# Attention with one float32r stack in place of two bfloat16 stacks, before a routed feed-forward layer

## The chip, the cores and the metric

The kernel runs on one core of a Trainium2 chip (trn2). The metric is the device time of one execution in microseconds (us); three executions were timed, and one more was taken by the hardware profiler. TensorE (PE in the rows) multiplies matrices, VectorE (DVE), ScalarE (ACT) and GpSimd (POOL) work on elements, and SyncE (SP) issues the transfers (DMA).

## The reference

Input x is 4 sequences of 1,024 tokens with 128 features in float32. There are 16 heads of 8 features. Cut to what matters:

```python
x = x + attention(layernorm(x))     # q, k with rotary factors; softmax over 1024 keys; per head hd = 8
#   scores = q @ k.T / sqrt(8);  attn = softmax(scores);  ctx = attn @ v;  out = ctx @ Wo.T
x = x + ffn(layernorm(x))           # expert_id = argmax(x @ wr + br) of 8 experts;
#   y = gelu(x @ w1[e] + b1[e]) @ w2[e] + b2[e], only the chosen expert's y counts
```

The router's argmax makes the kernel keep nearly all 24 bits of float32 in the attention.

## The kernel before

It has four stages. **project_inputs** (L187) normalizes the 4 batches, makes q and k with their rotary factors (`qk_rot`) and cuts each number into three bfloat16 pieces: the rounded value (DVE, L320), the rounded rest (POOL makes the rest at L283, ACT the piece at L358) and the rest of that (POOL, L287). They go to DRAM (`q_parts`, `k_parts`, L255), v goes to `v_ones` with a column of ones. **attend** (L395) is the attention. **route** and **expert_ffn** follow, and the change does not touch them.

Attention runs over 16 iterations (4 batches by 4 groups of 4 heads). A product of two 8-feature vectors in float32 is had by stacking the pieces along the partitions: each row of the stack is one piece of one feature of q against one piece of k. There are two stacks for each iteration. The *max* stack (`max_q`, `max_k`, 56 rows, held twice, in partitions 0 to 55 and 64 to 119) makes score tiles with queries on the partitions. DVE takes the maximum of each query over its 1,024 keys from them, and its negative is transposed, cut into pieces by POOL, written to DRAM and read back by SP as three more rows (`store_shift`, L448). The *exp* stack (`exp_q`, `exp_k`, 72 rows of products and these 3 of the shift against ones, 75 rows) makes the tiles again with keys on the partitions and the maximum already subtracted. ACT takes their exponential (`probs`), and PE multiplies it with v (`o_ps`).

An iteration has 16 steps. In each, PE's instructions stand in this order (L638 to L651): the product with v of the step (`probs_v`, 4 heads side by side in four groups of 32 output partitions; float32, so that 8 matmul records appear), two score tiles of the exp stack, two *max pairs* of the next iteration (`max_pair`: two 512-key halves, one in each copy of the rows), two more score tiles. Score tiles run 7 ahead of the product with v (`LEAD`) and go round 3 PSUM banks (`SBANKS`), so that tile n waits until the exponential of tile n-3 has been read out (L620). Max pairs go round two buffers (`m_ps`), so that pair u waits for DVE's maximum of pair u-2 (L601). In a step, ACT has 4 exponentials (L578) and DVE 2 maxima of 128 x 1024 (L542). The last iteration has no max pairs. Ahead of the first iteration stand 32 max pairs alone (L654), since there is nothing to run beside them.

SP loads the stacks of the iterations to come (`load_max_stacks`, `load_exp_stacks`, L122 and L133, 24 or 8 rows each transfer) when their buffers are free. In project_inputs it loads the first max stack between the stores of batch 1 and batch 2 (L268), and DVE's cast of batch 3 waits until the pieces of batch 2 have been stored (L319). A block ends for all engines together: attend begins when project_inputs has issued its last store.

## Time and profile before

| what | us |
|---|---|
| three timed runs | 1031.65, 1037.68, 1037.88 (median 1037.68) |
| profiled execution, its own time | 1033.67 |
| span of its instructions | 1030.7 |

The span is 3.0 us under the execution's own time. Time is counted from the span's start. In the views, a matmul record lasts from its start to its modelled end, so that records of matmuls that follow each other overlap; the distance from start to start is what a matmul costs the engine. PEld is the load of the weights, the operand that stays in the array. "x4" counts the instructions in a row.

### The profile page before, as it was taken

Reading aid. Unit: us, or ns where it says so; the run is one execution under the profiler, and the core shown is the slowest. Engines: PE = TensorE matmul, PEld = TensorE weight load, DVE = VectorE, ACT = ScalarE, POOL = GpSimd, SP = SyncE. Lnnn points to the kernel's source line nnn. Section 1 sums busy time; section 2 is a strip of 40 time slices with the busy share of each in tenths; the row PEclk is TensorE's granted clock in tenths of the full one; section 3 lists DMA queues with packets and bytes.
Section 4 is the critical chain, followed back from the end, with each engine's and each line's share of the span. In section 5 each row is a group of like instructions: output and inputs, shape, how many; then the busy total and the mean of one; then the engine's idle time right before and its main releaser. Section 6 shows DMA issues by size and latency. Waiting matters only on the chain. (4 is left out here: it accounts for less than half of the span.)

```text
span 1030.7 us, 20019 instructions
## 1 busy us (share of the span) xinstructions
PE 898.4 (87%) x5185; PEld 297.0 (29%) x5186; DVE 795.6 (77%) x1174; ACT 635.9 (62%) x1212; POOL 153.5 (15%) x274
## 2 busy tenths in 40 slices
PE   4735899999999999999999999999987487369996
PEld 2410122222222222222222222222214476236664
DVE  6929799999999999999999999999901466636664
ACT  1220488888888888888888888888884011023331
POOL 4650000000000000000000000000000143314444
PEclk9765699999999999999999999999997666579999
DMA  4555132241332522414224133252334842322221
GB/s 112 181 168 177 46 97 78 81 124 56 103 96 62 134 60 87 116 54 122 76 80 126 52 104 94 63 134 55 92 119 132 290 135 89 81 51 74 67 68 33
DMA packets 62173, 102.24 MB, mean 99 GB/s; under 512 B 19915, under 2 KB 40782, under 8 KB 55905
## 3 DMA queue, kind: packets, MB, share of 16 engines
q1 hardware_dynamic: 58752, 95.06, 32.4%
q0 software_dynamic: 2816, 6.32, 1.8%
q10 hardware_dynamic: 576, 0.53, 0.2%
q8 instruction: 13, 0.21, 0.1%
q14 instruction: 16, 0.12, 0.0%
HBM read 76.55 MB, written 25.84 MB: 99 GB/s over the span
## 5 line engine op out<-in xcount | busy, mean ns | idle before, releaser
L542 DVE TENSOR_REDUCE neg_max<-m_ps 128x1 f32<-128x1024 f32 x512 | 601.6, 1219 | 59.9 <-PE m_ps L604 58.8
L578 ACT ACTIVATE probs<-s_ps 128x512 f32<-128x512 f32 x1024 | 553.9, 597 | 137.6 <-PE s_ps L623 132.9
L623 PE MATMUL s_ps<-exp_q,exp_k 75*128 75x512 bf16 x1024 | 311.7, 386 | 3.6 <-ACT probs L578 3.6
L634 PE MATMUL o_ps<-probs,v_sb 128*9 128x512 f32 x2048 | 268.6, 596 | 0.9 <-ACT probs L578 0.7
L604 PE MATMUL m_ps<-max_k,max_q 56*128 56x512 bf16 x1024 | 170.9, 398 | 30.2 <-DVE neg_max L542 16.4
L623 PEld LDWEIGHTS s_ps<-exp_q,exp_k 75*128 75x128 bf16 x1024 | 60.3, 97 | 291.0 <-ACT probs L578 288.9
L517 POOL TENSOR_TENSOR neg_pieces<-neg_t,zero_row 128x32 bf16<-128x32 f32 x32 | 8.1, 252 | 632.3 <-DVE neg_t L548 632.3
L604 PEld LDWEIGHTS m_ps<-max_k,max_q 56*128 56x128 bf16 x1024 | 48.8, 93 | 181.1 <-issue 114.9
L1175 DVE TENSOR_TENSOR pre<-h_ps,b_sb 128x512 f32<-128x512 f32 x40 | 27.7, 692 | 46.6 <-PE h_ps L1229 46.6
L634 PEld LDWEIGHTS o_ps<-probs,v_sb 128*9 128x9 f32 x2048 | 30.4, 88 | 106.4 <-ACT probs L578 90.1
L1208 ACT COPY x_t<-xt_ps 128x128 f32<-128x128 f32 x40 | 10.6, 266 | 72.8 <-PE xt_ps L1237 72.8
L1229 PE MATMUL h_ps<-w_sb,x_t 128*128 x80 | 46.5, 664 | 8.2 <-issue 5.8
L1158 POOL DMA_INDIRECT out<-final,row_res x40 | 39.9, 998 | 20.9 <-POOL gate_pool L1155 16.5
L1255 PE MATMUL y_ps<-w_sb,hid_t 128*128 x320 | 42.5, 276 | 0.3 <-issue 0.2
L381 PE MATMUL qk_ps<-xn_t,wqk_sb 128*128 128x512 f32 x32 | 25.9, 985 | 15.4 <-ACT xn_t L347 15.4
L1255 PEld LDWEIGHTS y_ps<-w_sb,hid_t 128*128 128x128 f32 x320 | 38.9, 192 | 0.7 <-issue 0.7
L975 PE MATMUL ct_ps<-ident_sb,raw 128*128 128x128 f32 x128 | 27.0, 399 | 13.6 <-DMA raw<-ctx_raw 9.9
L1215 ACT ACTIVATE hid<-pre 128x512 f32<-128x512 f32 x40 | 25.2, 630 | 21.6 <-DVE pre L1175 21.6
L799 POOL DMA_INDIRECT sorted_rows<-rows,slot x32 | 31.2, 976 | 9.0 <-issue 8.1
L975 PEld LDWEIGHTS ct_ps<-ident_sb,raw 128*128 128x128 f32 x128 | 25.8, 220 | 14.8 <-DMA raw<-ctx_raw 10.2
L812 DVE CAST before_sb<-before_f 128x256 bf16<-128x256 f32 x1 | 0.3, 294 | 37.9 <-PEq L403 37.9
L355 ACT COPY v_stage<-v_ps 128x128 f32<-128x128 f32 x32 | 5.8, 304 | 36.4 <-PE v_ps L387 23.0
(117 smaller groups left out, 497.7 us busy)
## 6 DMA issues: line engine op xcount, KB each, us to landing
max_q<-q_parts SPq DMA_DIRECT2D x68, 192.0 KB
max_k<-k_parts SPq DMA_DIRECT2D x68, 192.0 KB
exp_q<-q_parts SPq DMA_DIRECT2D x48, 192.0 KB
exp_k<-k_parts SPq DMA_DIRECT2D x48, 192.0 KB
ctx_raw<-ctx_sb SPq DMA_DIRECT2D x32, 256.0 KB, 3.3
raw<-ctx_raw SPq DMA_DIRECT2D x8, 1024.0 KB, 6.3
q_parts<-qk_pieces SPq DMA_DIRECT2D x4, 768.0 KB, 3.6
k_parts<-qk_pieces SPq DMA_DIRECT2D x4, 768.0 KB, 3.6
```

The source lines that it names most:

```text
L381: last = nc.tensor.matmul(qk_ps[:, t, h * HALF:(h + 1) * HALF], wqk_sb[:, t, :], xn_t[:, h * HALF:(h + 1) * HALF], start=True, stop=True)
L542: nc.vector.tensor_reduce(neg_max[:, hf, col:col + 1], m_ps[u % 2][:], mybir.AxisListType.XY, ALU.max, negate=True).then_inc(m_free, 1)
L578: nc.scalar.activation(probs[t % 2][:, j, :], s_ps[s_bank(par, n)][:], ACT.Exp, scale=QK_SCALE).then_inc(exp_done, 1)
L604: last = nc.tensor.matmul(m_ps[u % 2][:, kh, :], max_q[par][rows, j, qc * P:(qc + 1) * P], max_k[par][rows, j, kh * HALF:(kh + 1) * HALF], ...
L623: nc.tensor.matmul(s_ps[s_bank(par, n)][:], exp_k[par][0:SCORE_ROWS, j, kc * P:(kc + 1) * P], exp_q[par][0:SCORE_ROWS, j, hf * HALF:(hf + ...
L634: last = nc.tensor.matmul(o_ps[j * QUAD:j * QUAD + VW, :], v_sb[par][:, kc, j, :], probs[t % 2][:, j, :], start=(kc == 0), stop=(kc == TIL ...
L799: nc.gpsimd.indirect_dma_start(sorted_rows, bass.IndirectOffsetOnAxis(ap=slot[h][:, c:c + 1], axis=0), rows[h][:, c, :], None).then_inc(se ...
L975: last = nc.tensor.transpose(ct_ps[:, c * NG + g, :], raw[h][:, g, c * P:(c + 1) * P], ident_sb[:])
L1158: nc.gpsimd.indirect_dma_start(out, bass.IndirectOffsetOnAxis(ap=token, axis=0), final[p][:], None, bounds_check=B * S - 1, oob_is_err=Fal ...
L1175: nc.vector.tensor_tensor(pre[p % 2][:], h_ps[p % 2][:], b1_sb[:, bass.ds(e, 1), :].rearrange("p o f -> p (o f)"), ALU.add).then_inc(pre_r ...
L1229: nc.tensor.matmul(h_ps[p % 2][:], x_t[p][:], w1_sb[:, bass.ds(e, 1), :].rearrange("p o f -> p (o f)"), start=True, stop=True).then_inc(h_ ...
L1255: last = nc.tensor.matmul(y_ps[p % 2][:, 0:D], hid_t[p % 2][:, f, :], w2_sb[:, bass.ds(e, 1), f, :].rearrange("p o d -> p (o d)"), start=( ...
```

## The change

The number of pieces falls from 3 to 2: `qk_hi` keeps the upper 12 significant bits (a bitwise and with 0xFFFFF000 on DVE) and `qk_lo` is the rest (POOL), both stored as float32. The matmuls of maxima and scores read them as float32r (the trace of before has no float32r matmul; its float32 matmuls appear as two records each). 2 x 2 pieces x 8 features are 32 rows of products. One stack serves both purposes: 64 rows for each head, heads 0 and 2 of a group in partitions 0 to 63, heads 1 and 3 in 64 to 127. Rows 32 to 61 are zeros on the side of q and ones on that of k, rows 62 and 63 take the shift. A maximum reads rows 0 to 61, a score all 64. There are three such stacks in turn (`q_st`, `k_st`, `v_sb`), loaded two iterations ahead. The shift has two float32 pieces, made by multiplying with 4097 and subtracting (4 POOL instructions for a half, as before), stored by 2 transfers in place of 3 and read back by 2 in place of 1. ACT's cast of the second piece goes away. The order of PE's instructions in a step changes too.

```diff
-PIECES = 3
+PIECES = 2
 PRODUCTS = PIECES * PIECES * HD
-SCORE_ROWS = PRODUCTS + PIECES
-MAX_ROWS = (2 * PIECES + 1) * HD
+MAX_ROWS = 64 - PIECES
+SCORE_ROWS = MAX_ROWS + PIECES
+HI_MASK = 0xFFFFF000
+SPLIT = 4097.0
+PAIRS = G // 2
+STACKS = 3
 NTILES = B * TILES
 QK_SCALE = 1.0 / float(np.sqrt(HD))
...
+PARTS = 16 * PIECES
+STACK_LOAD = 16 * 9
+
+
+def load_stack(sp, q_parts, k_parts, v_ones, i, q_dst, k_dst, v_dst, done):
+
+    for jj in range(2):
+        for a in range(PIECES):
+            row = 64 * jj + a * PIECES * HD
+            rows = slice(row, row + PIECES * HD)
+            q_src = q_parts[a, bass.ds(i, 1), jj].rearrange("o c pr s -> c o (pr s)").to_broadcast([HD, PIECES, PAIRS * S])
+            sp.dma_start(q_dst[rows].rearrange("p pr s -> p (pr s)"), q_src).then_inc(done, 16)
+            k_src = k_parts[:, bass.ds(i, 1), jj].rearrange("b o c pr s -> (o c) b (pr s)")
+            sp.dma_start(k_dst[rows].rearrange("p pr s -> p (pr s)"), k_src).then_inc(done, 16)
+    sp.dma_start(v_dst[:].rearrange("p c j w -> p (c j w)"),
+                 v_ones[bass.ds(i, 1)].rearrange("o p f -> (o p) f")).then_inc(done, 16)
 
...
+            sp.wait_ge(v_out, 16)
+            for i in range(2):
+                load_stack(sp, q_parts, k_parts, v_ones, i, q_st[i], k_st[i], v_sb[i], stack_in[i])
...
-                    pool.wait_ge(piece0_done, 2 * b + t + 1)
-
-                    pool.wait_ge(piece2_done, 2 * b)
-                    nc.gpsimd.tensor_tensor(qk_rest[:, t, :], qk_rot[:, t, :], qk_pieces[:, 0, t, :],
-                                            ALU.subtract).then_inc(rest_done, 1)
-                for t in range(2):
-                    pool.wait_ge(piece1_done, 2 * b + t + 1)
-                    nc.gpsimd.tensor_tensor(qk_pieces[:, 2, t, :], qk_rest[:, t, :], qk_pieces[:, 1, t, :],
-                                            ALU.subtract).then_inc(piece2_done, 1)
+                    pool.wait_ge(hi_done, 2 * b + t + 1)
+
+                    pool.wait_ge(parts_out[t], b * PARTS)
+                    nc.gpsimd.tensor_tensor(qk_lo[:, t, :], qk_rot[:, t, :], qk_hi[:, t, :],
+                                            ALU.subtract).then_inc(lo_done, 1)
 
 
 
             pool.wait_ge(ones_set, 1)
-            for n, exp_k in enumerate(stacks[3]):
-                nc.gpsimd.memset(exp_k[64:96, :, :], 1.0).then_inc(shift_ones, 1)
-                pool.wait_ge(shift_ones, n + 1)
+            def shift_start(tiles, value, before):
+
+                for n in range(2 * len(tiles)):
+                    row = 64 * (n % 2) + PRODUCTS
+                    nc.gpsimd.memset(tiles[n // 2][row:row + QUAD, :, :], value).then_inc(shift_set, 1)
+                    pool.wait_ge(shift_set, before + n + 1)
+
+            shift_start(q_st[0:1], 0.0, 0)
+            shift_start(k_st, 1.0, 2)
             batch(0)
+            pool.wait_ge(lo_done, 2)
+            shift_start(q_st[1:], 0.0, 8)
...
-                    nc.vector.tensor_copy(qk_pieces[:, 0, t, :], qk_rot[:, t, :]).then_inc(piece0_done, 1)
+                    nc.vector.tensor_scalar(qk_hi[:, t, :].bitcast(U32), qk_rot[:, t, :].bitcast(U32), HI_MASK, None,
+                                            ALU.bitwise_and).then_inc(hi_done, 1)
...
-                for t in range(2):
-                    act.wait_ge(rest_done, 2 * b + t + 1)
-                    nc.scalar.copy(qk_pieces[:, 1, t, :], qk_rest[:, t, :]).then_inc(piece1_done, 1)
...
+            for jj in range(2):
+                row = 64 * jj + MAX_ROWS
+                src = shift_rows[hf, :, 0:16].rearrange("a (pr jj c) q -> jj a pr (c q)", pr=PAIRS, jj=2)[jj]
+                sp.dma_start(q_st[r][row:row + PIECES, :, hf * HALF:(hf + 1) * HALF], src).then_inc(shift_in[hf], 16)
...
-            load_exp_stacks(sp, q_parts, k_parts, 0, exp_q[0], exp_k[0], exp_in[0])
-            sp.dma_start(v_sb[0][:].rearrange("p c j w -> p (c j w)"), v_ones[0]).then_inc(exp_in[0], VLOAD)
-            load_max_stacks(sp, q_parts, k_parts, 1, max_q[1], max_k[1], max_in[1])
             store_shift(sp, 0, 0, 0)
 
-            def iteration(i, par, last=False):
-                store_shift(sp, i, 1, par)
-                if not last:
-
-                    sp.wait_ge(m_free, 2 * M_HALF * (i + 1))
-                    load_max_stacks(sp, q_parts, k_parts, (i + 2) % NIT, max_q[par], max_k[par], max_in[par])
-
-                    if not (isinstance(i, int) and i == 0):
+            def iteration(i, r, first=False, loads=True, last=False):
+                store_shift(sp, i, 1, r)
+                if loads:
+
+                    n = (r + 2) % STACKS
+                    if not first:
                         sp.wait_ge(pv_done, STEPS * i)
-                    load_exp_stacks(sp, q_parts, k_parts, i + 1, exp_q[1 - par], exp_k[1 - par], exp_in[1 - par])
-                    sp.dma_start(v_sb[1 - par][:].rearrange("p c j w -> p (c j w)"),
-                                 v_ones[bass.ds(i + 1, 1)].rearrange("o p f -> (o p) f")).then_inc(exp_in[1 - par], VLOAD)
+                    load_stack(sp, q_parts, k_parts, v_ones, i + 2, q_st[n], k_st[n], v_sb[n], stack_in[n])
 
...
-            def max_pair(m, par, hf, u, prev=True):
+            def max_half(m, r, hf, u, kh, prev=True):
 
                 qc, j = 4 * hf + u // G, u % G
-                if prev or u >= 2:
+                if kh == 0 and (prev or u >= 2):
 
                     pe.wait_ge(m_free, 2 * M_HALF * m + M_HALF * hf + u - 1)
-                for kh in range(2):
-                    rows = slice(64 * kh, 64 * kh + MAX_ROWS)
-                    last = nc.tensor.matmul(m_ps[u % 2][:, kh, :], max_q[par][rows, j, qc * P:(qc + 1) * P],
-                                            max_k[par][rows, j, kh * HALF:(kh + 1) * HALF], start=True, stop=True)
-                last.then_inc(m_ready, 1)
-
-            def score_tile(i, par, n):
+                rows = slice(64 * (j % 2), 64 * (j % 2) + MAX_ROWS)
+                inst = nc.tensor.matmul(m_ps[u % 2][:, kh, :], q_st[r][rows, j // 2, qc * P:(qc + 1) * P].bitcast(F32R),
+                                        k_st[r][rows, j // 2, kh * HALF:(kh + 1) * HALF].bitcast(F32R),
+                                        start=True, stop=True)
+                if kh == 1:
+                    inst.then_inc(m_ready, 1)
+
+            def score_tile(i, r, n):
 
                 if n >= TILES_PER_IT:
-                    i, par, n = i + 1, 1 - par, n - TILES_PER_IT
+                    i, r, n = i + 1, (r + 1) % STACKS, n - TILES_PER_IT
                 if n == 0:
-
-                    pe.wait_ge(exp_in[par], (i + (2 - par)) * ((EXP_LOAD + VLOAD) // 2))
                     pe.wait_ge(shift_in[0], SHIFT_LOAD * (i + 1))
                 if n == TILES_PER_IT // 2:
                     pe.wait_ge(shift_in[1], SHIFT_LOAD * (i + 1))
                 if not (isinstance(i, int) and i == 0 and n < SBANKS):
 
-                    pe.wait_ge(exp_done, s_last_user(i, par, n))
+                    pe.wait_ge(exp_done, TILES_PER_IT * i + n + 1 - SBANKS)
                 t, j = n // G, n % G
                 hf, kc = t // TILES, t % TILES
-                nc.tensor.matmul(s_ps[s_bank(par, n)][:], exp_k[par][0:SCORE_ROWS, j, kc * P:(kc + 1) * P],
-                                 exp_q[par][0:SCORE_ROWS, j, hf * HALF:(hf + 1) * HALF],
+                rows = slice(64 * (j % 2), 64 * (j % 2) + SCORE_ROWS)
+                nc.tensor.matmul(s_ps[s_bank(r, n)][:], k_st[r][rows, j // 2, kc * P:(kc + 1) * P].bitcast(F32R),
+                                 q_st[r][rows, j // 2, hf * HALF:(hf + 1) * HALF].bitcast(F32R),
                                  start=True, stop=True).then_inc(s_ready, 1)
 
-            def probs_v(i, par, t, first):
+            def probs_v(i, r, t, first):
                 pe.wait_ge(exp_done, TILES_PER_IT * i + G * (t + 1))
                 if t % TILES == 0 and not (first and t == 0):
 
                     pe.wait_ge(ctx_copied, 2 * i + t // TILES)
                 kc = t % TILES
                 for j in range(G):
-                    last = nc.tensor.matmul(o_ps[j * QUAD:j * QUAD + VW, :], v_sb[par][:, kc, j, :],
+                    last = nc.tensor.matmul(o_ps[j * QUAD:j * QUAD + VW, :], v_sb[r][:, kc, j, :],
                                             probs[t % 2][:, j, :], start=(kc == 0), stop=(kc == TILES - 1))
                 last.then_inc(pv_done, 1)
 
-            def iteration(i, par, first=False, last=False):
+            def iteration(i, r, loaded, first=False, last=False):
+                nxt = (r + 1) % STACKS
                 for t in range(STEPS):
-                    hf = t // TILES
-                    probs_v(i, par, t, first)
-                    for k in range(G):
+                    hf, u = t // TILES, 2 * (t % TILES)
+                    probs_v(i, r, t, first)
+
+                    def score(k):
                         n = G * t + LEAD + k
                         if not (last and n >= TILES_PER_IT):
-                            score_tile(i, par, n)
-                        if k == 1 and not last:
-                            if t == 0:
-
-                                pe.wait_ge(max_in[1 - par], (i + 2 + par) * (MAX_LOAD // 2))
-                            for u in range(2):
-                                max_pair(i + 1, 1 - par, hf, 2 * (t % TILES) + u)
-
-            pe.wait_ge(max_in[0], MAX_LOAD)
-            for u in range(2 * M_HALF):
-                max_pair(0, 0, u // M_HALF, u % M_HALF, prev=u >= M_HALF)
+                            score_tile(i, r, n)
+
+                    def top(n, kh):
+                        if not last:
+                            if t == 0 and n == 0 and kh == 0:
+
+                                pe.wait_ge(stack_in[nxt], STACK_LOAD * loaded)
+                            max_half(i + 1, nxt, hf, u + n, kh)
+
+                    top(0, 0)
+                    score(0)
+                    top(0, 1)
+                    score(1)
+                    score(2)
+                    top(1, 0)
+                    top(1, 1)
+                    score(3)
+
+            pe.wait_ge(stack_in[0], STACK_LOAD)
+            for hf in range(2):
+                for u in range(0, M_HALF, 2):
+                    for kh in range(2):
+                        for n in range(2):
+                            max_half(0, 0, hf, u + n, kh, prev=hf > 0)
             for n in range(LEAD):
                 score_tile(0, 0, n)
```

PE in a step of iteration 0 before (`o_ps` is the product with v, `s_ps` scores, `m_ps` maxima):

```order
L634 MATMUL o_ps<-probs0,v_sb0 9x512 x4
L623 MATMUL s_ps1<-exp_q0,exp_k0 128x512
L623 MATMUL s_ps2<-exp_q0,exp_k0 128x512
L604 MATMUL m_ps0<-max_k1,max_q1 128x512 x2
L604 MATMUL m_ps1<-max_k1,max_q1 128x512 x2
```

The same step in the changed kernel, whole, to the next product with v:

```order
L609 MATMUL o_ps<-probs0,v_sb0 9x512 x4
L578 MATMUL m_ps0<-k_st1,q_st1 128x512
L598 MATMUL s_ps1<-q_st0,k_st0 128x512
L578 MATMUL m_ps0<-k_st1,q_st1 128x512
L598 MATMUL s_ps2<-q_st0,k_st0 128x512
L598 MATMUL s_ps0<-q_st0,k_st0 128x512
L578 MATMUL m_ps1<-k_st1,q_st1 128x512 x2
L598 MATMUL s_ps1<-q_st0,k_st0 128x512
L609 MATMUL o_ps<-probs1,v_sb0 9x512 x4
```

The maxima's halves have moved between the scores. By `score_tile` and `max_half`, the partitions that the eight matmuls read are, in this order: 0-61, 64-127, 0-61, 0-63, 64-127, 64-125, 64-125, 0-63.

PE ahead of the first iteration (32 max pairs), before:

```order
L604 MATMUL m_ps0<-max_k0,max_q0 128x512 x2
L604 MATMUL m_ps1<-max_k0,max_q0 128x512 x2
L604 MATMUL m_ps0<-max_k0,max_q0 128x512 x2
L604 MATMUL m_ps1<-max_k0,max_q0 128x512 x2
```

and in the changed kernel:

```order
L578 MATMUL m_ps0<-k_st0,q_st0 128x512
L578 MATMUL m_ps1<-k_st0,q_st0 128x512
L578 MATMUL m_ps0<-k_st0,q_st0 128x512
L578 MATMUL m_ps1<-k_st0,q_st0 128x512
```

The second half of a maximum into `m_ps0` now stands behind the first half of one into `m_ps1`.

POOL at the start of project_inputs, before:

```order
L275 MEMSET v_stage 128x128
L294 MEMSET exp_k 32x4096 x2
L283 ISA
L283 TENSOR_TENSOR qk_rest<-qk_rot,qk_pieces 128x1024 x2
L287 TENSOR_TENSOR qk_pieces<-qk_rest,qk_pieces 128x1024 x2
```

and in the changed kernel:

```order
L251 MEMSET v_stage 128x128
L269 MEMSET q_st 32x2048 x2
L269 MEMSET k_st 32x2048 x6
L259 ISA
L259 TENSOR_TENSOR qk_lo<-qk_rot,qk_hi 128x1024 x2
L269 MEMSET q_st 32x2048 x4
```

There are 12 memsets in place of 2 (8 of them ahead of batch 0), and 2 tensor operations for a batch in place of 4.

## Rows read from the trace of the kernel before

**Rows 1.** The page's busy time of each engine over the whole span

```profile
PE 898.4 (87%) x5185; PEld 297.0 (29%) x5186; DVE 795.6 (77%) x1174; ACT 635.9 (62%) x1212; POOL 153.5 (15%) x274
```

**Rows 2.** The page's costliest group: busy us, mean ns; idle before it and its releaser

```profile
L542 DVE TENSOR_REDUCE neg_max<-m_ps 128x1 f32<-128x1024 f32 x512 | 601.6, 1219 | 59.9 <-PE m_ps L604 58.8
```

**Rows 3.** Busy time by stage: project, first maxima, a middle iteration, the last, the rest

```profile
0.00:78.20 78.20, 37.88 (x130) 21.69 (x133) 47.63 (x145) 19.50 (x50) 41.34 (x24) 0.81 0.49 156
78.20:117.00 38.80, 22.43 (x71) 3.92 (x71) 37.26 (x36) 3.90 (x7) 2.04 (x9) 0.50 0.37 114
369.60:411.50 41.90, 41.88 (x257) 8.56 (x257) 38.04 (x35) 35.46 (x67) 1.99 (x8) 1.00 0.31 90
746.70:782.30 35.60, 31.13 (x181) 6.22 (x182) 1.89 (x3) 31.34 (x61) 0.99 (x4) 1.00 0.27 86
```

Columns: stretch, its length, busy us (instructions) of PE, PEld, DVE, ACT and POOL, granted TensorE clock (1.00 is 2.4 GHz, 0.50 is 1.2 GHz), DMA share, GB/s.

**Rows 4.** Timeline of one step of a middle iteration: start us, us, what [idle before]

```profile
402.04 0.60 PE L623 MATMUL s_ps<-exp_q,exp_k 75*128 75x512 bf16 x2
402.46 2.17 ACT L578 ACTIVATE probs<-s_ps 128x512 f32<-128x512 f32 x4 [0.43 <-PE s_ps L623]
402.57 0.61 PE L604 MATMUL m_ps<-max_k,max_q 56*128 56x512 bf16 x4
403.00 2.36 DVE L542 TENSOR_REDUCE neg_max<-m_ps 128x1 f32<-128x1024 f32 x2 [0.27 <-PE m_ps L604]
403.12 0.61 PE L623 MATMUL s_ps<-exp_q,exp_k 75*128 75x512 bf16 x2
403.65 1.05 PE L634 MATMUL o_ps<-probs,v_sb 128*9 128x512 f32 x8
404.63 0.60 PE L623 MATMUL s_ps<-exp_q,exp_k 75*128 75x512 bf16 x2
```

**Rows 5.** Timeline of one step of the last iteration, which has no max pairs

```profile
757.19 0.82 PE L623 MATMUL s_ps<-exp_q,exp_k 75*128 75x512 bf16 x3
757.62 2.06 ACT L578 ACTIVATE probs<-s_ps 128x512 f32<-128x512 f32 x4 [0.31 <-PE s_ps L623]
...
758.27 0.39 PE L623 MATMUL s_ps<-exp_q,exp_k 75*128 75x512 bf16 x1 [0.26 <-ACT probs L578]
...
758.59 1.05 PE L634 MATMUL o_ps<-probs,v_sb 128*9 128x512 f32 x8
...
759.57 0.39 PE L623 MATMUL s_ps<-exp_q,exp_k 75*128 75x512 bf16 x1
```

**Rows 6.** Durations by line, ns min/median/max: float32 and bfloat16 matmuls of 512 columns

```profile
L623 PE MATMUL s_ps<-exp_q,exp_k x1024: 379/389/634, 113.7 to 781.2; 75*128 75x512 bf16 x171
L1229 PE MATMUL h_ps<-w_sb,x_t x80: 592/692/1217, 910.7 to 1018.1; 128*128 x80
```

**Rows 7.** Two windows of the first float32 matmul after a pause, and of it and its follower

```profile
951.32 0.69 PE L1229 MATMUL h_ps<-w_sb,x_t 128*128 x1 [0.38 <-issue]
951.32 1.12 PE L1229 MATMUL h_ps<-w_sb,x_t 128*128 x2 [0.38 <-issue]
```

**Rows 8.** Timelines of DVE and PE in the first maxima

```profile
78.89 5.75 DVE L542 TENSOR_REDUCE neg_max<-m_ps 128x1 f32<-128x1024 f32 x5
...
81.30 0.61 PE L604 MATMUL m_ps<-max_k,max_q 56*128 56x512 bf16 x2 [0.52 <-DVE neg_max L542]
```

**Rows 9.** project_inputs: POOL's memsets and casts, DVE beside them, SP's loads and stores

```profile
1.10 7.07 POOL L294 MEMSET exp_k<- 32x4096 bf16 x2
...
26.54 4.21 POOL L287 TENSOR_TENSOR qk_pieces<-qk_rest,qk_pieces 128x1024 bf16<-128x1024 f32 x2
26.66 2.04 DVE L172 TENSOR_SCALAR mv<-mv 128x8 f32<-128x8 f32 x1
...
56.69 0.43 SPq L255 DMA_DIRECT2D q_parts<-qk_pieces  x1
...
66.42 0.69 DVE L320 CAST qk_pieces<-qk_rot 128x1024 bf16<-128x1024 f32 x1 [4.88 <-DMA q_parts<-qk_pieces]
```

**Rows 10.** DMA share and rate while stacks are loaded

```profile
84.00:100.00 16.00, 8.45 (x30) 1.46 (x28) 15.96 (x16) 0.00 (x0) 0.99 (x4) 0.50 0.54 157
```

161 lines of the change are left out of this document (65 added, 96 removed).

## The prediction

> **What bounds the kernel now.** I read the busy times first [rows 1]: PE works 87% of the span, DVE 77%, and DVE's maxima alone are 601.6 us [rows 2]. Such averages mix stages, so the table by stage comes next [rows 3]: projecting takes 78.2 us, the first maxima alone 38.8, a middle iteration 41.90 (fifteen of them hold most of the time), the last 35.6. In a middle iteration PE is busy 41.88 of 41.90 us at the full clock, ACT 35.46, DVE 38.04. PE is the bound there, with DVE near behind.
>
> The timeline of one step says what fills PE [rows 4]. Two score tiles start at 402.04, four max halves at 402.57, two score tiles at 403.12, the product with v at 403.65, the next scores at 404.63: 2.59 us, 2.62 on average (41.90 / 16). Two scores take 0.60 us where one takes 0.38 [rows 6], so tiles follow each other at 0.22 (0.213 of streaming); four max halves take the same 0.61, so the two halves of a pair, in partitions 0-63 and 64-127, run at once. Three groups of two such slots are 1.29 us of streaming, and 0.86 is two passes of the product with v, where a float32 pass of 512 columns costs 0.43 (1.12 - 0.69) [rows 7]. That makes 2.15; the other 0.45 falls at the four changes of group, about 0.1 each: from the start of the second score (402.26) plus 0.21 of streaming to 402.57 are 0.10 us in which nothing streams.
>
> The last iteration matters as much, because PE has no max pairs there and still takes 2.38 us a step [rows 5]. It is a chain through ACT: first score at 757.19, done 0.39 later, its exponential from 757.62 for 0.60, then the fourth score, which needs that PSUM bank, at 758.27; the product with v 0.32 after that (0.21 of streaming, 0.10 of change), the next first score 0.98 later at 759.57. The change keeps `LEAD` 7 and 3 banks, so 2.38 is a floor for every step whatever the maxima cost. DVE's floor is lower: five maxima in 5.75 us are 1.13 apart [rows 8], 2.27 for two.
>
> **The middle iterations.** The eight matmuls after the product with v now alternate between the halves of the array: 0-63 or 64-127. If two that follow each other on opposite halves run at once, as the max halves of before do, the order (maximum low, score high | maximum low | score low, score high | maximum high | maximum high, score low) needs 5 slots instead of 6, and only two changes of group are left instead of four. At 0.22 a slot PE would need 5 x 0.22 + 0.86 + 0.2 = 2.16 us, less than the chain. So PE's work leaves the path and the chain of 2.38 is late next, if float32r behaves as bfloat16.
>
> It need not. The float32 matmul that comes first after a pause takes 0.692 us, one that follows 0.592 [rows 6, 7]: its weights, 128 columns, are loaded first, and that costs 0.100. A bfloat16 score pays 0.389 - 0.379 = 0.010 [rows 6]. Two float32r matmuls on the chain load their weights with nothing streaming in their half of the array: the first score (after the change from the product with v) and the fourth (its load stands behind the wait for the exponential). With 0.09 more for each, the step is 2.377 + 0.18 = 2.56 us. I take this value, since a float32r weight has four bytes as the float32 one has; the bounds are 2.38 (loads as bfloat16) and, for the loads, 2.66 (the high score's load waits for the low maximum's, 0.1 more). The streaming of a float32r column has bounds too: 0.22 us a slot as bfloat16, 0.43 as a float32 pass. I take 0.22, since a float32 pass appears to do double work (two records, each of twice the bfloat16 time); the other is a rival below.
>
> An iteration is then 16 x 2.555 = 40.9, plus 0.15 for its start, where the output is copied out (an estimate), = 41.0 us: 0.9 less, 15 times: -13. The last iteration grows by 0.18 in 15 steps: +2.7.
>
> The Trainium skill ("TensorE: Matmul & The Clock Gate", Weight-path perf modes) says that the fast load of weights is on when there are 128 of them and the type is not FP32. It speaks against this change if float32r counts as FP32, and for the lower bound if it does not; the sum would be -13 by the first and -55 by the second. The 0.100 against 0.010 of the rows agrees with it for float32 and bfloat16.
>
> **The first maxima.** Before, DVE never waits: 1.13 us each [rows 8]. Now the halves are issued as first half of u, first half of u+1, second half of u, second half of u+1. The first half of u+1 waits for maximum u-1, the last one DVE has to do, and the second half of u is queued behind it on PE. So DVE has nothing to do until that half is made: 0.06 for the wait (the five maxima end at 84.64, so one ends at 81.25, and a max pair starts at 81.30), 0.61 for a half at the clock of 0.50 that this stage has [rows 3, 8], 0.15 for the load of weights (0.10 at the full clock, more at half; an estimate), 0.04 to start, plus the 0.08 by which maxima now overlap: 0.93 for each pair of maxima, 15 times, +14. Bounds: +8.5 at the full clock without the load (0.57 each); +20 if a half streams twice as long. In the steady steps the same wait costs nothing: the second maximum's halves come 0.65 us after the first's, behind scores, and DVE has 0.29 us of slack.
>
> **Projecting.** Removed: for each batch two POOL subtractions (4.21 us for both) and two casts of ACT. The small DVE operations that waited for POOL (L172 took 2.04 us while POOL was in its first [rows 9]) go free, and the stores come some 4 us earlier. Added: 12 memsets of 32 x 2048 in place of 2 of 32 x 4096, 3.5 us each [rows 9]; by elements 1.75 us each, 21 us in place of 7. Eight of them stand ahead of batch 0, to about 15 us, and four more between batch 0 and 1. DVE's norm of batch 0 comes at 7 to 11 us and may have to wait for them one at a time, up to 5 us; then as much again for batch 2's. The bytes of the pieces grow from 6 to 8 a number. SP then loads two stacks and their v (18 transfers, 2 x 1.17 MB) where it loaded one max stack (12, 1.79 MB), and batch 2's stores land behind them, as before (issued at 56.69, landed at 66.4, when DVE goes on [rows 9]). At the 157 GB/s that stack loads reach [rows 10], 0.55 MB more is +3.5 us. The end is shorter by POOL's 4.2. I count 0; bounds -5 (memsets hidden) and +6 (both delays on the path). This stage is read least surely.
>
> **What costs nothing.** A middle iteration moves 1.17 MB in place of 3.1, but DMA share was 0.31 [rows 3] and nothing waited for it. The shift takes 2 stores and 2 loads instead of 3 and 1; it is made 6 steps (15 us) before it is needed, and two more iterations of buffers make loads earlier. POOL's four small operations stay four. DVE's bitwise and takes the place of a cast of the same size. The rest of the program is unchanged.
>
> **Sum.** -13 + 2.7 + 14 + 0 = +4 on the profiled execution's 1033.7: 1037.4. Its own time is 4 us under the median of the timed runs, 1037.68, by which the sum is 1041.4. I forecast 1039, no change that can be told: a measurement of this kernel can tell about 1%, 10 us.
>
> **Rivals.**
> - *Loads of weights stay hidden or short* (chain of 2.38). For it: bfloat16 pays 0.010 only, and in a stream float32 loads cost nothing. Against it: both loads stand behind a stop. 16 x 2.377 + 0.15 = 38.2 an iteration, -3.7 x 15 = -55, no growth of the last, first maxima +11: -44, about 991.
> - *A float32r column streams as slowly as a float32 pass, 0.43.* Slower, and decided from the point where five slots pass the chain (about 0.26 us a slot). Step: 0.1 + 5 x 0.427 + 0.1 + 0.86 + 0.09 = 3.29 us, 52.7 an iteration, +10.8 x 15 = +162; last iteration 2.96 a step, +9; first maxima +20: about 1226. For it: the only four-byte rows of the trace stream at 0.43. Against: those carry two records' worth of pieces.
> - *Halves of the array get in each other's way.* If only the loads do, 2.66 a step: +12, +4, +15 = +31, about 1068. If opposite halves do not overlap at all, 8 slots: 0.1 + 1.73 + 0.1 + 0.86 + 0.09 = 2.88, 46.2 an iteration: +64 and +17, about 1118. Against both: the max halves start together and use the two halves of the array just so [rows 4].
>
> The Trainium skill ("TensorEngine Tiling (Array Packing)", Key Properties) says that a change of tiling mode drains TensorE while tiles of one mode load and multiply independently. The 0.10 at each change agrees; by the rule this change loses two of four drains and none of its pairs gets in the way, which speaks against the third rival.
>
> **How the numbers follow.** My forecast 0.42 (own range 1019 to 1056, for steps of 2.48 to 2.62 and projecting at its bounds), short loads 0.28, slow streaming 0.10, halves in the way 0.15, something else 0.05. Faster by over 1% (below 1027): 0.28 and 0.07 of my own case's lower end, 0.35. Slower (above 1048): 0.25, 0.02 of the rest and 0.08 of my case's upper end, 0.35. Within: 0.30. The range, 988 to 1078, takes in the bounds of the loads and leaves out slow streaming and the 8 slots.
>
> **What would show it.** Right: in a middle step the first score recorded at about 0.48 us and the fourth likewise, the step 2.56, DVE idle 0.3 and PE waiting for ACT ahead of the fourth score; in the first maxima two maxima every 3.2 us with a gap ahead of every second one; attend beginning near 78 us. Wrong: scores of 0.39 right after the product with v (short loads), matmuls 0.43 apart on one half (slow streaming), a score starting a whole slot after the maximum issued with it (no overlap), or a shift load that lands after its score is due.

## The result and the profile after

The changed kernel takes 1072.03 us (median of 4 runs, 1071.6 to 1072.46), the kernel before 1036.99 beside it: ratio 1.035 (1.031 to 1.038), slower by 35 us where no change was forecast. The span of the profiled execution grew from 1030.7 to 1070.7 us, by 40.0. Busy times say little of why. DVE's idle time ahead of its maxima, 91.1 us in the second row below, grew by 31 us against [rows 2]. The page's part 1 and 5 of the changed kernel:

```profile
PE 913.8 (85%) x5185; PEld 445.3 (42%) x5186; DVE 801.4 (75%) x1174; ACT 607.9 (57%) x1204; POOL 153.6 (14%) x276
L518 DVE TENSOR_REDUCE neg_max<-m_ps 128x1 f32<-128x1024 f32 x512 | 603.6, 1220 | 91.1 <-PE m_ps L578 90.2
```

The same table by stage as [rows 3] (project, first maxima to the first product with v, a middle iteration, the last) and, as a fifth row, a stretch in the middle of attention that has nothing like it before:

```profile
0.00:82.70 82.70, 35.20 (x130) 20.41 (x131) 50.60 (x145) 11.79 (x41) 41.02 (x26) 0.81 0.55 180
82.70:136.00 53.30, 33.97 (x72) 13.69 (x72) 38.72 (x36) 4.14 (x7) 1.58 (x7) 0.50 0.06 22
352.80:394.40 41.60, 41.60 (x257) 17.59 (x256) 38.07 (x35) 34.03 (x67) 2.01 (x8) 1.00 0.18 45
785.20:823.70 38.50, 31.74 (x177) 8.85 (x177) 1.62 (x3) 31.38 (x61) 1.01 (x4) 1.00 0.05 16
302.40:314.00 11.60, 7.36 (x32) 2.87 (x32) 5.01 (x6) 5.96 (x12) 1.00 (x4) 0.73 0.13 36
```

In 11.6 us of the last row PE makes 32 matmuls, some two steps' worth, where it should make four and a half steps. A list of the distances from one product with v to the next finds four such places: at the end of iterations 3, 6, 9 and 12 a step takes 7.68, 8.11, 8.09 and 4.26 us in place of 2.6, and after the first three of them one or two more take 3.2 to 4.0. Taking the time of the undisturbed iterations (41.6) off the seven iterations concerned (3, 4, 6, 7, 9, 10, 12) leaves 23.2 us. So the 40.0 us of the span are:

| where | us |
|---|---|
| project_inputs (the first max matmul at 82.69, not 78.17) | +4.5 |
| first maxima, to the first product with v | +14.4 |
| iteration 0 | +0.3 |
| the 14 middle iterations, long steps left out (41.6 to 41.8 each, not 41.90) | -3.9 |
| the four places with long steps | +23.2 |
| last iteration (38.47, not 35.58) | +2.9 |
| after attention | -1.4 |

A middle step of the changed kernel, as [rows 4]:

```profile
421.37 0.50 PE L578 MATMUL m_ps<-k_st,q_st 62*128 62x512 f32 x1
421.37 0.18 PEld L598 LDWEIGHTS s_ps<-q_st,k_st 64*128 64x128 f32 x1
421.37 0.50 PE L598 MATMUL s_ps<-q_st,k_st 64*128 64x512 f32 x1
...
421.71 0.40 PE L578 MATMUL m_ps<-k_st,q_st 62*128 62x512 f32 x1
421.71 0.63 PE L598 MATMUL s_ps<-q_st,k_st 64*128 64x512 f32 x2
421.92 2.06 ACT L554 ACTIVATE probs<-s_ps 128x512 f32<-128x512 f32 x4 [0.53 <-PE s_ps L598]
...
422.15 2.36 DVE L518 TENSOR_REDUCE neg_max<-m_ps 128x1 f32<-128x1024 f32 x2 [0.24 <-PE m_ps L578]
422.57 0.18 PEld L598 LDWEIGHTS s_ps<-q_st,k_st 64*128 64x128 f32 x1 [0.32 <-ACT probs L554]
422.57 0.50 PE L598 MATMUL s_ps<-q_st,k_st 64*128 64x512 f32 x1
423.00 0.12 PEld L609 LDWEIGHTS o_ps<-probs,v_sb 128*9 128x9 f32 x8 [0.25 <-ACT probs L554]
423.00 1.05 PE L609 MATMUL o_ps<-probs,v_sb 128*9 128x512 f32 x8
423.97 0.18 PEld L578 LDWEIGHTS m_ps<-k_st,q_st 62*128 62x128 f32 x1 [0.86 <-DVE neg_max L518]
```

A maximum's half and a score start together at 421.37 on opposite halves of the array; two scores in a row take 0.63 us where one matmul takes 0.40, so a slot is 0.23 to 0.24. Of the scores between 320 and 430 us about half are recorded at 0.49 to 0.50 us, as the first and the fourth here, and the others at 0.38 to 0.39, as those whose weights could be loaded before. The fourth score at 422.57 waits for ACT. Against the chain of [rows 5], the distances are: first score to its exponential 0.55 (was 0.43), to the fourth score 0.65 (0.65), to the product with v 0.43 (0.32), to the next first score 0.97 (0.98). The sum is 2.60, the forecast 2.56.

The first maxima, as [rows 8]; DVE waits 0.89 us ahead of every second one, two in 3.25 us:

```profile
87.24 2.36 DVE L518 TENSOR_REDUCE neg_max<-m_ps 128x1 f32<-128x1024 f32 x2 [0.89 <-PE m_ps L578]
...
88.52 0.79 PE L578 MATMUL m_ps<-k_st,q_st 62*128 62x512 f32 x1 [0.90 <-DVE neg_max L518]
...
89.65 1.22 PE L578 MATMUL m_ps<-k_st,q_st 62*128 62x512 f32 x3 [0.34 <-DVE neg_max L518]
90.49 1.22 DVE L518 TENSOR_REDUCE neg_max<-m_ps 128x1 f32<-128x1024 f32 x1 [0.89 <-PE m_ps L578]
```

project_inputs, as [rows 9]: POOL's memsets, DVE's `xn` beside them (4.65 us for its 8 operations, where the kernel before takes 2.14), and DVE's `bitwise_and`, which waits 14 us for the landing of the stores that SP issued at 62.34 to 64.12, behind its 18 loads:

```profile
4.81 11.11 POOL L269 MEMSET k_st<- 32x2048 f32 x6
...
12.44 4.65 DVE L288 TENSOR_SCALAR xn<-x_all,mv,rstd 128x128 f32<-128x128 f32 x8
...
62.34 0.38 SPq L230 DMA_DIRECT2D q_parts<-qk_hi  x1
...
74.31 0.69 DVE L300 TENSOR_SCALAR qk_hi<-qk_rot 128x1024 uint32<-128x1024 uint32 x1 [14.26 <-DMA q_parts<-qk_lo]
```

And the first of the four places, around the end of iteration 3:

```profile
302.45 0.49 PE L578 MATMUL m_ps<-k_st,q_st 62*128 62x512 f32 x1
303.12 2.07 ACT L554 ACTIVATE probs<-s_ps 128x512 f32<-128x512 f32 x4 [2.13 <-PE o_ps L609]
303.77 0.18 PEld L598 LDWEIGHTS s_ps<-q_st,k_st 64*128 64x128 f32 x1 [1.14 <-ACT probs L554]
...
309.15 0.13 PEld L609 LDWEIGHTS o_ps<-probs,v_sb 128*9 128x9 f32 x8 [3.72 <-issue]
309.15 1.89 PE L609 MATMUL o_ps<-probs,v_sb 128*9 128x512 f32 x8 [3.41 <-issue]
310.98 0.29 PEld L578 LDWEIGHTS m_ps<-k_st,q_st 62*128 62x128 f32 x1 [1.70 <-issue]
```

First ACT has idled 2.13 us. That its releaser is named as PE, which had long been done, means that something else held it. Then PE idles 3.41 us for "issue", that is for nothing that the profile shows, and then its product with v takes 1.89 us where 1.05 is usual, so it works at the lower level of its clock, 1.2 GHz (the granted clock is 0.50 from 307.7 to 314.5 us). What the engines have in common there is the end of a loop body: both now loop over three iterations in a turn (PE iterations 1 to 12, ACT 1 to 15), where both looped over two before. The page's part 3 has two queues for instructions; first the kernel before, then the changed one:

```profile
q8 instruction: 13, 0.21, 0.1%
q14 instruction: 16, 0.12, 0.0%
```

```profile
q8 instruction: 47, 0.77, 0.3%
q14 instruction: 39, 0.32, 0.1%
```

In the kernel before neither queue moved anything between 242 and 746 us. The branch instructions themselves show where PE stood. Those of PE's sequencer that lasted over 0.8 us during attention (start, us):

```
before         none
changed        305.33 3.54   437.16 4.04   569.83 3.96      (the loop's end, L649)
flat_pe        none
flat_act       303.99 3.38   433.35 3.74   563.10 3.56
before_body4   329.97 3.68   502.37 3.88
```

During each of the three branches in the row of the changed kernel, a packet of the first queue, q8, moves (during the first, at 306.39 us for 1.13). ACT's branches are recorded as short (300.46 us, 0.06 long), but ACT's next instruction stands at 302.92. It comes 2.4 us after the branch at all four jumps back, and 0.2 to 0.3 us after it in the kernel before.

The last three rows of the table are experiments, told below. My theory after this: a loop body of three iterations does not stay in the engines' instruction memory, so each jump back fetches code while the engine stands. The rivals: the longer body is innocent and the float32r work or the waits whose counts are kept in registers over three stacks cost the time; or the loads of the third stack do.

### The profile page after: what moved, and what is told of

Same layout as the page of the kernel before. It is cut to its first block and busy times, and to the rows that moved or that the text cites. A ratio compares the mean times of both kernels' runs of the same rounds, so it can differ in the third digit from the quotient of the medians.

```text
span 1070.7 us, 19485 instructions
## 1 busy us (share of the span) xinstructions
PE 913.8 (85%) x5185; PEld 445.3 (42%) x5186; DVE 801.4 (75%) x1174; ACT 607.9 (57%) x1204; POOL 153.6 (14%) x276
## 5 line engine op out<-in xcount | busy, mean ns | idle before, releaser
L518 DVE TENSOR_REDUCE neg_max<-m_ps 128x1 f32<-128x1024 f32 x512 | 603.6, 1220 | 91.1 <-PE m_ps L578 90.2
L554 ACT ACTIVATE probs<-s_ps 128x512 f32<-128x512 f32 x1024 | 533.7, 604 | 194.9 <-PE s_ps L598 184.7
L578 PE MATMUL m_ps<-k_st,q_st 62*128 62x512 f32 x1024 | 352.9, 463 | 39.4 <-PEq L168 20.4
L598 PE MATMUL s_ps<-q_st,k_st 64*128 64x512 f32 x1024 | 376.7, 455 | 9.4 <-ACT probs L554 9.4
L609 PE MATMUL o_ps<-probs,v_sb 128*9 128x512 f32 x2048 | 272.8, 605 | 12.4 <-issue 11.2
L578 PEld LDWEIGHTS m_ps<-k_st,q_st 62*128 62x128 f32 x1024 | 158.9, 194 | 283.9 <-DVE neg_max L518 241.8
L598 PEld LDWEIGHTS s_ps<-q_st,k_st 64*128 64x128 f32 x1024 | 170.5, 187 | 112.9 <-ACT probs L554 101.1
L493 POOL TENSOR_TENSOR neg_wide<-neg_t,split_by 128x32 f32<-128x32 f32 x32 | 8.1, 252 | 665.6 <-DVE neg_t L524 665.6
L359 PE MATMUL qk_ps<-xn_t,wqk_sb 128*128 128x512 f32 x32 | 22.1, 854 | 8.8 <-ACT xn_t L328 6.3
```

The lines of the kernel that those rows point to most:

```text
L518: nc.vector.tensor_reduce(neg_max[:, hf, col:col + 1], m_ps[u % 2][:], mybir.AxisListType.XY, ALU.max, negate=True).then_inc(m_free, 1)
L554: nc.scalar.activation(probs[t % 2][:, j, :], s_ps[s_bank(r, n)][:], ACT.Exp, scale=QK_SCALE).then_inc(exp_done, 1)
L578: inst = nc.tensor.matmul(m_ps[u % 2][:, kh, :], q_st[r][rows, j // 2, qc * P:(qc + 1) * P].bitcast(F32R), k_st[r][rows, j // 2, kh * HALF ...
L598: nc.tensor.matmul(s_ps[s_bank(r, n)][:], k_st[r][rows, j // 2, kc * P:(kc + 1) * P].bitcast(F32R), q_st[r][rows, j // 2, hf * HALF:(hf + ...
L609: last = nc.tensor.matmul(o_ps[j * QUAD:j * QUAD + VW, :], v_sb[r][:, kc, j, :], probs[t % 2][:, j, :], start=(kc == 0), stop=(kc == TILES ...
```

## The experiments

The medians of the kernel before in these sessions were 1032.6 to 1037.0; where a kernel was timed once, I compare spans and places, and its total is worth no more than a few us.

### flat_both, flat_pe, flat_act: the loops written out

```diff
-            iteration(0, 0, 1, first=True)
-            with pe.Fori(0, (NIT - 1) // STACKS - 1) as turn:
-                for n in range(1, STACKS + 1):
-                    iteration(STACKS * turn + n, n % STACKS, turn + (n + 1) // STACKS + 1)
-            for i in range(NIT - STACKS, NIT):
-                iteration(i, i % STACKS, (i + 1) // STACKS + 1, last=i == NIT - 1)
+            for i in range(NIT):
+                iteration(i, i % STACKS, (i + 1) // STACKS + 1, first=i == 0, last=i == NIT - 1)
```

That is PE's; ACT's likewise. flat_pe has only the first, flat_act only the second, flat_both the two.

> PE's and ACT's loops over the iterations are written out (16 iterations in a row, no jump back); the work and its order stay. Theory (code): the loop body of three iterations has outgrown what the engine keeps of its code, so that each jump back waits for code; the changed kernel has three product-with-v steps of 7.7 to 8.1 us where others have 2.6, with slow steps of 4.0 and 3.2 behind them, and one of 4.3: 23 us in all. They go away: 1072 - 23 = 1049, each step 2.59 to 2.74. Rival (data): a stack or a shift lands late every third iteration: the long steps stay, 1072. Rival (registers): waits computed from the loop's register are slow: then every step gets shorter, not three.

> Only PE's loop is written out, ACT's stays. Theory (code): PE's own wait (3.5 us at its jump and the half clock behind it) goes, ACT's wait at its jump (2 us, of which PE feels 1.3) stays: about 1072 - 17 = 1055, with four steps of about 3.9 us, one for each of ACT's jumps back. Rival (data): 1072.

> Only ACT's loop is written out, PE's stays. Theory (code): PE's wait stays with the slow clock behind it, ACT's goes: about 1072 - 6 = 1066, three steps of 6 to 7 us. Rival (data): 1072.

Measured: flat_both 1051.31 us (4 runs; span 1046.7, 24.0 less than the changed kernel's), ratio to before 1.017 (1.014 to 1.021). No step was long; an iteration took 41.8 throughout. The same stretch as above, now with full work and the full clock:

```profile
302.40:314.00 11.60, 11.52 (x76) 4.90 (x69) 10.70 (x10) 9.40 (x19) 1.02 (x4) 1.00 0.15 44
```

flat_pe 1061.26, 6 over what I expected: PE's long branches are gone, four steps of 4.29 to 4.62 us are left, at the four ends of ACT's body:

```profile
301.43 0.60 ACT L554 ACTIVATE probs<-s_ps 128x512 f32<-128x512 f32 x1 [0.53 <-PE s_ps L598]
304.43 2.07 ACT L554 ACTIVATE probs<-s_ps 128x512 f32<-128x512 f32 x4 [2.41 <-PE o_ps L609]
```

flat_act 1063.25, 3 under it: ACT's idle is gone, PE's three are left (5.92, 6.28, 6.09, each followed by 3.8):

```profile
303.90 0.50 PE L596 MATMUL s_ps<-q_st,k_st 64*128 64x512 f32 x1
307.65 1.75 PE L607 MATMUL o_ps<-probs,v_sb 128*9 128x512 f32 x8 [3.25 <-issue]
```

The queues tell which is whose (q8 is PE's, q14 ACT's): q8 falls from 47 packets to 37 when PE's loop is written out, q14 from 39 to 22 when ACT's is. Written out, code is fetched all through attention too, and nothing waits for it. So 21 us (medians) of the 35 are the two loops' bodies, 9 to 11 from either (by one run each). The waits counted in registers went too in these runs, so this alone does not acquit them.

### before_body4: the kernel before with a longer body

```diff
-            with pe.Fori(0, NIT // 2 - 1) as pair:
-                iteration(2 * pair + 1, 1)
-                iteration(2 * pair + 2, 0)
-            iteration(NIT - 1, 1, last=True)
+            with pe.Fori(0, 3) as quad:
+                for n in range(1, 5):
+                    iteration(4 * quad + n, n % 2)
+            for i in range(13, NIT):
+                iteration(i, i % 2, last=i == NIT - 1)
```

> The kernel before, bfloat16 stacks as they were, with PE's loop of 7 turns of 2 iterations changed to 3 turns of 4. Theory (code): the longer body alone brings the waits: two or three steps some 4 to 5 us too long, about +12 us, 1049, and PE's code is fetched all through the attention. Rival (float32r or the three stacks are the cause): no long step, 1037.

Measured 1045.46 us, span 1043.6 against 1030.7. Nothing of the change is in it, and it has the same stop after iterations 4 and 8:

```profile
333.93 1.90 PE L634 MATMUL o_ps<-probs,v_sb 128*9 128x512 f32 x8 [3.42 <-issue]
```

with 44 packets on q8. That settles it for PE: the length of the body, not float32r, the stacks or the registers' counts. ACT's body was not made longer in the kernel before; for ACT the cause rests on flat_act and flat_both, and on the stop standing only at the ends of the body, while the register counts are in every iteration.

How long is too long? A middle iteration has 256 matmuls, as many weight loads and 99 instructions on registers and branches in the trace, 611 on PE, and 148 on ACT. Bodies of about 1,222 (PE) and 300 (ACT) do not stop, about 1,833 and 444 do. The packets bear the counts out: outside the stops they come every 17 to 18 us on q8 and every 35 to 36 us on q14, the times in which PE works off 256 of its 611 instructions and ACT 128 of its 148.

The Trainium skill ("Runtime: NRT & Kernel Launch", Instruction fetch mechanics) says that code comes in blocks of 16 KiB, 256 instructions, that PE holds 2,048 instructions and most other engines 512, and that a taken branch whose target is outside the current window of two blocks stops the engine until the target's block is fetched. The trace agrees with the stop, and with the block for PE (0.77 MB in 47 packets); ACT's packets are half as large (0.32 MB in 39). On the sizes it differs: by 2,048 and 512 instructions, bodies of 1,833 and 444 would fit, and they stop; by a window of two blocks PE's 1,222 would stop, and they do not. The measurement decides: if the length alone sets the limit, it lies between 1,222 and 1,833 for PE and between 300 and 444 for ACT. What sets it is open.

### bf16_stacks: the load of the weights

The changed kernel with `BF16` for the stacks, the pieces and the shift (and `tensor_copy` for the and, no `bitcast(F32R)`):

```diff
-                return [of_attention.enter_context(nc.sbuf_tensor(f"{name}{r}", shape, F32)) for r in range(STACKS)]
+                return [of_attention.enter_context(nc.sbuf_tensor(f"{name}{r}", shape, dt)) for r in range(STACKS)]
```

> The changed kernel with its two pieces, its stacks and the shift in bfloat16 (DVE's and becomes a rounding copy), so that maxima and scores are bfloat16 matmuls; it keeps only two bfloat16 pieces of each number and leaves out the low bits. Order, waits and shapes are those of the changed kernel, and the bytes of the stacks are half. Theory (the loads of float32r weights stand on the chain ahead of the first and the fourth score, 0.1 us each): both are recorded at 0.39 us instead of 0.50, the step falls from 2.59 to 2.38 to 2.43, a middle iteration from 41.8 to 38.2 to 38.9 us, the last iteration's step from 2.58 to 2.38; the total is about 1072 - 15 x 3.2 - 3 = 1021 us (1012 to 1028), with the long steps at the loop edges still there. Rival 1 (the order of the halves, or PE's changes of tile, bounds the step): it stays at 2.55 to 2.6 and the total at 1063 to 1072. Rival 2 (DVE is next): the step is 2.45 to 2.5 and DVE shows no idle time in it.

Measured 1008.98 us, below the range I gave (1012 to 1028). The step is 2.38, an iteration 38.42 and the last one's step 2.37:

```profile
460.37 0.39 PE L597 MATMUL s_ps<-q_st,k_st 64*128 64x512 bf16 x1
...
460.79 2.06 ACT L553 ACTIVATE probs<-s_ps 128x512 f32<-128x512 f32 x4 [0.31 <-PE s_ps L597]
...
461.44 0.39 PE L597 MATMUL s_ps<-q_st,k_st 64*128 64x512 bf16 x1
461.76 0.12 PEld L608 LDWEIGHTS o_ps<-probs,v_sb 128*9 128x9 f32 x8 [0.23 <-issue]
461.76 1.05 PE L608 MATMUL o_ps<-probs,v_sb 128*9 128x512 f32 x8
462.74 0.09 PEld L577 LDWEIGHTS m_ps<-k_st,q_st 62*128 62x128 bf16 x1 [0.86 <-DVE neg_max L517]
```

The distances are 0.42, 0.65, 0.32 and 0.98, against 0.43, 0.65, 0.32 and 0.98 in [rows 5]. A weight load is recorded at 93 ns where float32r takes 183. The order, the waits and the halves are those of the changed kernel, so the two places at which the step lost 0.11 to 0.12 us are the type's. Both are matmuls whose load could not be hidden, and float32r scores whose load was hidden are recorded at 0.38 to 0.39 too: the loads. The total fell by 63 us: 50 of them in the iterations, 11 in projecting and 3 in the first maxima. The fall in projecting, where half the bytes go to DRAM and back, is what my range had no room for. The run also shows what the order itself is worth with numbers two bytes wide: 38.4 us an iteration, the prediction's lower bound being 38.2.

### max_order: the first maxima

```diff
-                    for kh in range(2):
-                        for n in range(2):
+                    for n in range(2):
+                        for kh in range(2):
                             max_half(0, 0, hf, u + n, kh, prev=hf > 0)
```

> The changed kernel with the first maxima issued maximum by maximum (both halves of u, then both of u+1) instead of half by half across two. Theory (DVE waits 0.89 us ahead of every second maximum because the first half of u+1, which waits for maximum u-1, stands on PE ahead of the second half of u): the gap goes, DVE's maxima follow each other at 1.13 us, the stage is 36 us instead of 49.8, and the time falls by 14, to about 1058 us; the rest of the trace stays as it is. Rival (one float32r half at the low clock, or two halves on one half of the array, is too slow for DVE): two halves in a row are over 1.13 us, a gap stays ahead of every maximum, and the time is 1065 to 1072.

Measured 1062.12 us, 10 less, not 14; by places the first maxima take 43.3 us in place of 53.3. Of the gap 0.17 is left ahead of every second maximum, two in 2.53 us:

```profile
90.79 2.35 PE L578 MATMUL m_ps<-k_st,q_st 62*128 62x512 f32 x4 [0.18 <-DVE neg_max L518]
...
92.05 2.36 DVE L518 TENSOR_REDUCE neg_max<-m_ps 128x1 f32<-128x1024 f32 x2 [0.17 <-PE m_ps L578]
```

So the theory holds for 0.72 of the 0.89, and my rival for the rest: from a free buffer to the second half's end two float32r halves on one half of the array take 1.26 us at 1.2 GHz (90.79 to 92.05), more than DVE's 1.13.

### one_stack and late_memset: what delays projecting

one_stack loads only the first stack in project_inputs; late_memset moves the eight memsets of stacks 1 and 2 to the start of attention:

```diff
-            for i in range(2):
-                load_stack(sp, q_parts, k_parts, v_ones, i, q_st[i], k_st[i], v_sb[i], stack_in[i])
+            load_stack(sp, q_parts, k_parts, v_ones, 0, q_st[0], k_st[0], v_sb[0], stack_in[0])
...
+            load_stack(sp, q_parts, k_parts, v_ones, 1, q_st[1], k_st[1], v_sb[1], stack_in[1])
             store_shift(sp, 0, 0, 0)
```

```diff
-            shift_start(k_st, 1.0, 2)
+            shift_start(k_st[0:1], 1.0, 2)
             batch(0)
-            pool.wait_ge(lo_done, 2)
-            shift_start(q_st[1:], 0.0, 8)
```

> The changed kernel with only the first stack loaded in project_inputs (9 transfers, 1.2 MB); the second is loaded when attention starts. Theory (18 loads stand on SP ahead of batch 2's stores, whose landing releases DVE's and of batch 3 at 74.3 us): the stores land 5 us or more earlier, the and runs by 69, the first maximum's matmul starts at 76 to 78.5 us instead of 82.7, and the time is about 1067 us. Rival (POOL's memsets and DVE's longer operations beside them set the end): the first matmul stays at 82 or later and the time at 1072. An iteration 0 that waits for the second stack would show as a long first step there and give the gain back.

> The changed kernel with the memsets of the stacks 1 and 2 moved from project_inputs to the start of attention on POOL; four memsets stay ahead of batch 0. Theory (DVE's longer operations and POOL's own queue run late because of the twelve memsets: xn took 4.65 and 6.03 us instead of 2.14): the first q and k product of PE starts at 15 us instead of 18.7, the first maximum's matmul at 77 to 79 us instead of 82.7, and the time is 1066 to 1068. Rival (the stores behind SP's 18 loads set the end alone): the first product comes earlier, but the first maximum stays at 82 or later and the time at 1072.

In one_stack DVE's `bitwise_and` runs at 65.23, not 74.31, and the first max matmul starts at 73.60 (better than the 76 expected):

```profile
65.23 0.69 DVE L299 TENSOR_SCALAR qk_hi<-qk_rot 128x1024 uint32<-128x1024 uint32 x1 [5.11 <-DMA q_parts<-qk_lo]
```

In late_memset `xn` has its 2.15 us back, the `bitwise_and` runs at 66.44 and the first max matmul at 74.81 (expected 77 to 79):

```profile
11.16 2.15 DVE L286 TENSOR_SCALAR xn<-x_all,mv,rstd 128x128 f32<-128x128 f32 x8
```

So each is worth 8 to 9 us there. The totals, 1067.27 and 1067.75, gained 4 to 5: one_stack lost 2.5 us behind attention and the rest at the loop edges and in iteration 0; late_memset lost 3 at the loop edges, whose size changes from run to run (at iteration 12 it had steps of 5.07 and 4.03, not one of 4.26). That POOL's memsets slow DVE's `xn` fits the Trainium skill ("GPSIMD Engine Reference", Key points): the two engines share their way to SBUF, and DVE's operations in a two-port mode contend for it. No row shows in which mode `xn` runs.

### best and before_late: all of it, and whom it is owed to

best is the changed kernel with both loops written out, max_order, late_memset, the second stack loaded when attention starts, and the first one loaded behind batch 2's stores. before_late does this last edit alone in the kernel before:

```diff
-            batch(0)
-            batch(1)
+            for b in range(B - 1):
+                batch(b)
...
-            with sp.Fori(2, B) as b:
-                batch(b)
+            batch(B - 1)
```

> The changed kernel with four edits: PE's and ACT's loops over the iterations written out, the first maxima issued maximum by maximum, the first stack loaded behind the stores of batch 2 and the second when attention starts, and the memsets of the stacks 1 and 2 moved from project_inputs to the start of attention. If the parts add up as the single runs say: 1072 - 21 (no fetch at loop edges, measured) - 14 (first maxima) - 5 to -8 (projecting) = 1030 us (1025 to 1036), which is 0.994 (0.989 to 0.999) of the kernel before; steps of 2.59 throughout. Rival (projecting gains nothing or the memsets beside iteration 0 delay DVE): 1035 to 1042, the same as before.

> The kernel before with its first max stack loaded behind the stores of batch 2 instead of between batch 1 and 2. It asks whether the lead of the best version over the kernel before comes from the change or from this place of the load alone. Theory (12 loads of 1.79 MB stand ahead of batch 2's stores, whose landing lets DVE go on at 66.42): the stores land some 5 us earlier, the first max pair starts at 72 to 75 us instead of 78.2, the time is 1030 to 1033, ratio 0.995 to 0.998. Rival (the loads then come last and attention waits for them): 1036 to 1040, ratio 1.00 or above. In either case the best version stays ahead by 5 us or more.

Measured: best 1024.90 us (6 runs, 1023.39 to 1026.07), ratio 0.990 (0.988 to 0.992) to the kernel before: a lead of 1%, small but outside the noise, and a little better than I expected, since projecting gained more. Its first max matmul starts at 65.02, 17.7 earlier than in the changed kernel, about the sum of the two edits' 9.1 and 7.9; DVE's maxima follow at two in 2.53 us from there, and an iteration takes 41.77. The lead over the kernel before does not come from the new step: projecting is 13.1 us shorter, while the first maxima (+4.5) and the last iteration (+2.9) are longer and the 14 middle iterations gain only 1.9 together.

before_late 1035.25 us (12 runs), ratio 1.000 (0.999 to 1.002): my theory fell and the rival stands. DVE's cast did run 4.8 us earlier (61.58), but attention then waited for the 12 loads:

```profile
78.28 0.13 PEld L603 LDWEIGHTS m_ps<-max_k,max_q 56*128 56x128 bf16 x4 [14.03 <-DMA max_k<-k_parts]
```

So this place of the load alone does not give the lead. I put the shorter projecting down to the smaller number of pieces to make; no run shows that by itself.

## Why the prediction was wrong where it was

The forecast was 1039, no change; the measured 1072 is 35 us slower. It lies outside the range of the forecast's own case (1019 to 1056) and inside the whole range (988 to 1078), whose upper part stood for loads in each other's way. That did not happen, so that the range held is luck.

- **The step that failed is one that was missing.** The part on what costs nothing took the three-fold loop bodies for free ("The rest of the program is unchanged"), and the sum has no term for them. Measured: +21 us by the medians of flat_both, +23 by places, for PE's stop at three jumps back and ACT's at four (flat_pe, flat_act, before_body4). With it the sum of +4 would have been +25 to +27; the middle iterations (9 too much gain) and projecting (4.5) make up the rest of the 40. That the body grows from two iterations to three could be read from the diff; what that costs stood in no row of the kernel before.
- **Middle iterations, -13: a term of the wrong size.** The mechanism held: PE's work left the path, opposite halves run at once, ACT's chain with two exposed loads is the bound (bf16_stacks). Its size was off: the exposures are 0.12 and 0.11, not 0.09 each, the steps at which the output is copied out take 0.05 to 0.15 more, and the gain is 0.1 to 0.3 us an iteration, not 0.9: -4.
- **Last iteration, +2.7:** measured +2.9. **First maxima, +14:** +14.4; a gap of 0.89 ahead of every second maximum, where the parts of the working gave 0.86, and 3.25 for two maxima in place of 2.27, so 0.98 more where 0.93 was worked out.
- **Projecting, 0 with bounds -5 and +6:** +4.5, inside, but neither part was sized: two delays of 8 to 9 us each (I had 3.5 for the bytes and up to 5 for a memset) stand against a gain of some 13 from the work removed. This last figure is a difference (the first max matmul at 65.02 in best, with both delays gone, against 78.17); no run took the work out alone. The bound of -5 was wrong.
- **The rivals.** Short loads: no, the loads show (0.50 against 0.39 us). Slow streaming: no, matmuls follow at 0.24 at the full clock. Halves in each other's way: no, they start together; its 1068 was near the result by accident.
- The signs named for the middle step and the first maxima came: scores of 0.50, an idle DVE of 0.24, PE waiting for ACT ahead of the fourth score, two first maxima every 3.25 us. The one for projecting did not: attention began at 82.7, not near 78.

## What to carry to other kernels

Count the instructions of a loop body on each engine before making it longer; where the rotation of the buffers is written out in the body, more of them mean a longer one, and the stop at each jump back (2.4 us on ACT, 3.4 to 4.0 on PE, then a slow clock) can cost more than the rotation gives; written-out code had none. When PE's work leaves the critical path, work out the chain that is next with the costs of the new type at each pause: here the reordered step was worth 0.2 us in bfloat16 and almost nothing in float32r. In a short stage the price of added transfers and memsets is what they stand ahead of, so place them behind the last thing that another engine waits for.

## What the runs showed of the hardware that was not expected

- A jump back over about 1,833 instructions stops PE for 3.4 to 4.0 us, over about 444 stops ACT for 2.4 (about 1,222 and 300 do not), and after PE's stop the next product with v runs at 1.2 GHz (1.89 us for 1.05), so that one or two further steps are slow.
- float32r: matmuls of 512 columns follow each other at 0.24 us at 2.4 GHz, little over bfloat16's 0.22, as one record each; a weight load is recorded at 183 ns against bfloat16's 93, and costs 0.11 to 0.12 us after a pause.
- POOL's memsets of 32 rows went with a longer `xn` on DVE: 4.65 us for the 8 operations of batch 0 in place of 2.14, and 2.15 again with the memsets moved (late_memset).
